# A two-layer kernel whose expert pairs begin one slot earlier, with four more result buffers and some work of the slots in other places

### What does this kernel compute?

```python
def _L1_ffn_ref(hidden_states, W_A, W_B, W_up, W_down):
    x = hidden_states.reshape(-1, orig_shape[-1])
    gate_hidden = jnp.einsum('nh,erh->ner', x, W_A)
    scores = jnp.sqrt(jnp.sum(gate_hidden * gate_hidden, axis=-1))
    topk_scores, topk_idx = jax.lax.top_k(scores, K)        # K = 2 of 8
    topk_w = jax.nn.softmax(topk_scores, axis=-1)
    w_full = jnp.sum(jax.nn.one_hot(topk_idx, num_experts) * topk_w[..., None], axis=1)
    g = jnp.einsum('ner,efr->nef', gate_hidden, W_B)
    up = jnp.einsum('nh,efh->nef', x, W_up)
    y = jnp.einsum('nef,ehf->neh', jax.nn.silu(g) * up, W_down)
    out = jnp.einsum('neh,ne->nh', y, w_full)
...
x = x + _L1_attn_ref(xn, ...) + _L1_ffn_ref(xn, ...)
```

### What does the change do?

The first pair stands in slot 51 instead of 52, so that the program has 89 slots instead of 90. The ring of result buffers has thirteen instead of nine, the four new ones in another place of the arena. VectorE's product of pairs 1 to 11 stands at the head of its slot instead of behind the residual, bias and attention steps. All three parts of the third quarter's ranking stand in slot 51 instead of 49, 50 and 51, its places and weights one slot earlier; its scatters and stores begin in slot 54 instead of 55. The fourth quarter's scatters stay in slots 64 to 69. The last chunk's low part (normed_lo) is made one slot earlier. The first half of the results is loaded ahead of pair 35's rows instead of pair 34's, and combined from pair slot 32 on with four tokens' tiles a slot instead of from 30 with two. The remaining edits, left out here, count some events on fewer semaphores.

```diff
--- before.py
+++ after.py
@@ -76,31 +76,33 @@
 YROWS = YFIRST + 2 * T * P
 RING = 5
 RW = D + 4
-YBUFS = 9
+YBUFS = 13
+Y_LOW = 9
 PER_SLOT = 3
 COMP_AT = (1, 3, 5, 7)
 UP_HI_AT, UP_LO_AT = 3, 4
 WA_AT, WQKV_AT = 5, 7
 TANH_AT = (19, 17, 17, 15)
-WEIGH_AT = (20, 18, 18, 15)
+WEIGH_AT = (20, 18, 17, 15)
 ROOT_AT = (16, 16, 16, 14)
 ATT_B, ATT_A = 12, 14
 ATT_STEPS, ATT_PERIOD = 4, 6
 QUERY_AT, LAST_QUERY_AT = 7, 12
 ATT_ORDER = (0, 4, 1, 5, 2, 6, 3, 7)
-BACK_AT, BACK_STEP = 30, 2
-RESULTS_BEFORE = 34
+BACK_AT, BACK_STEP = 32, 4
+RESULTS_BEFORE = 35
 STORED_EARLY = 3
 W_PARTS = 4
-PAIR0 = 52
+PAIR0 = 51
 SLOTS = PAIR0 + NP + 2
 SCATTER_FROM = (33, 43, 54, 64)
-ROWS_FROM = 55
+SLOTS_AT = (17, 17, 17, 15)
+ROWS_FROM = 54
 RESULT_LAG = 1
 SCATTERS = ((1, 3, 3, 1, 1, 2, 1, 1, 3), (2, 2, 2, 3, 3, 0, 0, 2, 2))
 COUNT_BANK = (3, 3, 5, 5)
 COUNT_AT = (16, 16, 17, 14)
-RANK_AT = ((13, 14, 15),) * 3 + ((12, 13, 13),)
+RANK_AT = ((13, 14, 15),) * 2 + ((15, 15, 15), (12, 13, 13))
 TABLE_AT = ((19, 20, 21, 21),) * 3 + ((16, 17, 18, 19),)
 ARENA_WORDS = 53000
 ARENA_AT = 16640
...
@@ -332,12 +334,15 @@
         QEX = view(rI + 3072, 2, CH)
         XRB = view(rI + 4096, RING, 2, RW)
         AMT = view(rI + 4096 + RING * 2 * RW, 2, 4, P)
-        YB = view(rW + 2560, YBUFS, 2, D)
-        KTHF = view(rW + 2560 + YBUFS * 2 * D, RING, 2)
-        DEST = view(rW + 2560 + YBUFS * 2 * D + 16, NP, 2).bitcast(I32)
-        WROW = view(rW + 2560 + YBUFS * 2 * D + 16 + 2 * NP, RING, 2)
-        KTHW = view(rW + 2560 + YBUFS * 2 * D + 32 + 2 * NP, RING, 2)
-        assert 2560 + YBUFS * 2 * D + 48 + 2 * NP <= 5120 and 2 * RING <= 16
+        k0 = rW + 2560 + Y_LOW * 2 * D
+        YB_LOW = view(rW + 2560, Y_LOW, 2, D)
+        YB_HIGH = view(rG + 2048, YBUFS - Y_LOW, 2, D)
+        KTHF = view(k0, RING, 2)
+        DEST = view(k0 + 16, NP, 2).bitcast(I32)
+        WROW = view(k0 + 16 + 2 * NP, RING, 2)
+        KTHW = view(k0 + 32 + 2 * NP, RING, 2)
+        assert 2560 + Y_LOW * 2 * D + 48 + 2 * NP <= 5120 and 2 * RING <= 16
+        assert (YBUFS - Y_LOW) * 2 * D <= 1024
         assert 4096 + RING * 2 * RW + 1024 <= 6528
 
         XTH, XTL = split_view("rows", rG, 2, 2 * P)
...
@@ -591,6 +592,11 @@
 
             return 16 * sum(blocks(n) for n in range(i % YBUFS, i + 1, YBUFS))
 
+        def result_buffer(i, n):
+
+            b = i % YBUFS
+            return YB_LOW[:, b, n, :] if b < Y_LOW else YB_HIGH[:, b - Y_LOW, n, :]
+
         def last_use(end, n):
 
             return end - 1 - (end - 1 - n) % YBUFS
...
@@ -871,7 +877,7 @@
                         pool.wait_ge(y_in1, i + 1)
                     pool.indirect_dma_start(
                         out=yrows, out_offset=bass.IndirectOffsetOnAxis(ap=DEST[:, i, n:n + 1], axis=0),
-                        in_=YB[:, i % YBUFS, n, :], in_offset=None).then_inc(st_rows[i % YBUFS], 16)
+                        in_=result_buffer(i, n), in_offset=None).then_inc(st_rows[i % YBUFS], 16)
                 stored[0] += m
 
             for slot in range(SLOTS):
...
@@ -1107,7 +1113,7 @@
                 if i >= YBUFS:
                     act.wait_ge(st_rows[i % YBUFS], rows_stored(i - YBUFS))
                 for n in range(blocks(i)):
-                    ins = nc.scalar.activation(YB[:, i % YBUFS, n, :], PS[6][:, P * n:P * (n + 1)], ACT.Copy,
+                    ins = nc.scalar.activation(result_buffer(i, n), PS[6][:, P * n:P * (n + 1)], ACT.Copy,
                                                scale=WROW[:, i % RING, n:n + 1])
                 ins.then_inc(y_in1, 1)
 
...
@@ -1685,6 +1691,8 @@
                 i = slot - PAIR0
                 if 0 <= i + 1 < NP:
                     rows_lo(i + 1)
+                if 0 < i < ATT_B:
+                    product(i)
                 c = due(slot, 1)
                 if c is not None:
                     residual(c)
...
@@ -1698,22 +1706,23 @@
                 c = due(slot, 3)
                 if c is not None:
                     negated_mean(c)
-                c = due(slot, 6)
+                c = due(slot, 6 if slot <= N0 * NCH else 5)
                 if c is not None:
                     normed_lo(c)
                 if i >= 0:
                     for n, step in attention_steps(i - 1):
                         attention_step(n, step)
+                if i == 0 or ATT_B <= i < NP:
+                    product(i)
                 if 0 <= i < NP:
-                    product(i)
                     places_of(i)
                 c = due(slot, 14)
                 if c is not None:
                     key_sum(2 * c)
                     key_sum(2 * c + 1)
                     query_features(c)
-                for bt, at in enumerate(COUNT_AT):
-                    if odd_due(slot, at + 1) == bt:
+                for bt, at in enumerate(SLOTS_AT):
+                    if odd_due(slot, at) == bt:
                         slots(bt)
                 for bt, at in enumerate(WEIGH_AT):
                     if odd_due(slot, at) == bt:
```

More of the change, by code:

```diff
@@ L396, in hyena_moe_program @@
         pool_chain = sem("pool_chain")
-        edge_set = sem("edge_set")
         res_mm = sem("res_mm")
         res_out = sem("res_out")
-        bout_in = sem("bout_in")
         g_mm = sem("g_mm")
@@ L448, in hyena_moe_program @@
         xn_lo = sem("xn_lo")
-        up_hi = sem("up_hi")
-        up_lo = sem("up_lo")
         comp_mm = sem("comp_mm")
@@ L662, in _ @@
                 sp.dma_start(dst, src).then_inc(ld_w1, 16)
-            sp.wait_ge(pool_set, 2)
+            sp.wait_ge(pool_set, 3)
             for e in range(E1):
@@ L816, in _ @@
                                                       op=ALU.add)
-                    ins.then_inc(bout_in, 1)
+                    ins.then_inc(pool_set, 1)
                     pool.wait_ge(gated, NI // 2)
@@ L833, in up_lo_part @@
                 if n == 0:
-                    pool.wait_ge(up_hi, 1)
+                    pool.wait_ge(split_hi, 3)
                 es = slice(2 * n, 2 * n + 2)
                 nc.gpsimd.tensor_tensor(out=GUL[:, es, F1W:2 * F1W], in0=UP1[:, es, :],
-                                        in1=GUH[:, es, F1W:2 * F1W].bitcast(F32), op=ALU.subtract).then_inc(up_lo, 1)
+                                        in1=GUH[:, es, F1W:2 * F1W].bitcast(F32), op=ALU.subtract).then_inc(split_lo, 1)
             def root_of_norms(bt):
@@ L891, in _ @@
                 if slot == UP_LO_AT + W_PARTS:
-                    pool.wait_ge(split_hi, 3)
+                    pool.wait_ge(split_hi, 4)
                     nc.gpsimd.tensor_tensor(out=WAL[:, :, :], in0=WA1, in1=WAH[:, :, :].bitcast(F32),
@@ L895, in _ @@
                 if slot == UP_LO_AT + W_PARTS + 1:
-                    pool.wait_ge(split_hi, 4)
+                    pool.wait_ge(split_hi, 5)
                     nc.gpsimd.tensor_tensor(out=WQKVL, in0=WQKV, in1=WQKVH.bitcast(F32), op=ALU.subtract)\
@@ L1039, in prepare @@
                     act.wait_ge(ld_w1, N_W1)
-                    nc.scalar.activation(GUH[:, :, F1W:2 * F1W], UP1, ACT.Copy).then_inc(up_hi, 1)
+                    nc.scalar.activation(GUH[:, :, F1W:2 * F1W], UP1, ACT.Copy).then_inc(split_hi, 1)
                 if slot == WA_AT:
@@ L1285, in shifted @@
                                                     xn[:, first + 1:first + P].bitcast(F32))
-                ins.then_inc(edge_set, 1)
+                ins.then_inc(fill_set, 1)
             statistics(0)
@@ L1408, in residual @@
                 if j == 0:
-                    dve.wait_ge(bout_in, 1)
+                    dve.wait_ge(pool_set, 2)
                 xs = X[:, TPC * j:TPC * (j + 1), :]
@@ L1576, in key_bias @@
                 if j == 0:
-                    dve.wait_ge(pool_set, 3)
+                    dve.wait_ge(pool_set, 4)
                 if j >= 3:
@@ L1768, in project @@
                 if n == NI - 2:
-                    pe.wait_ge(edge_set, 1)
+                    pe.wait_ge(fill_set, 5)
                 if n >= 4:
@@ L1995, in turn_normed @@
                     pe.wait_ge(gw_lo, PAIRS)
-                    pe.wait_ge(up_lo, W_PARTS)
+                    pe.wait_ge(split_lo, 2 + W_PARTS)
                 for t in range(TPC):
@@ L2005, in keys_values @@
                 if n == 0:
-                    pe.wait_ge(split_lo, 4)
+                    pe.wait_ge(split_lo, 2 + W_PARTS + 2)
                 if h == 0 and j:
@@ L2025, in expert_gates @@
                 else:
-                    pe.wait_ge(split_lo, 3)
+                    pe.wait_ge(split_lo, 2 + W_PARTS + 1)
                 if n == T - TPC:
```

### What does the profiler show before the change?

How to read it: one execution, slowest core, us unless ns; L and a number is a source line. 1 busy time by engine, 2 the same in 40 slices (tenths; PEclk the granted TensorE clock), 3 DMA queues, 4 the chain that set the end, 5 groups by cost and what they waited for, 6 DMA issues and landing times.

```text
span 635.0 us, 10595 instructions
## 1 busy us (share of the span) xinstructions
PE 561.2 (88%) x3218; PEld 464.0 (73%) x3218; DVE 433.6 (68%) x1151; ACT 312.2 (49%) x623; POOL 298.3 (47%) x268
## 2 busy tenths in 40 slices
PE   5899999999989998999999999997888797897870
PEld 2879985577778676888888888775666685776760
DVE  6858998819921794345467998998777674546563
ACT  4460346764424443244586467557658344445440
POOL 5620030006571464156342548877456656666661
PEclk9999999999999999999999999999999899999995
DMA  7350031400031600333222223204122222322626
GB/s 218 133 232 34 2 132 33 91 19 2 1 133 60 221 5 11 98 88 97 77 78 78 68 70 103 63 27 144 48 65 65 69 87 69 84 77 65 212 75 227
DMA packets 48381, 54.94 MB, mean 87 GB/s; under 512 B 7029, under 2 KB 40374, under 8 KB 47271
## 3 DMA queue, kind: packets, MB, share of 16 engines
q1 hardware_dynamic: 43542, 42.99, 21.7%
q0 software_dynamic: 4320, 8.99, 4.2%
q10 hardware_dynamic: 466, 2.31, 1.7%
HBM read 36.22 MB, written 15.94 MB: 82 GB/s over the span
## 4 chain that ended last, share of the span: by engine, by line
PE 27%; issue 13%; DVE 8%; POOL 8%; ACT 6%; DMA 3%; another core or an unknown queue 1%; POOLq 0%; SPq 0%; ACTq 0%; DVEq 0%
POOL result_rows L872 5%; PE banks L1759 4%; PE banks L1761 4%; PE banks L1760 4%; PE banks L1965 3%; PE banks L1879 2%; DMA arena<-result_rows 2%; PE banks L1871 2%; PE banks L2116 2%; POOL arena L887 1%; PE banks L1892 1%; PE banks L1893 1%; DMA result_rows<-arena 1%; DVE arena L1618 1%; PE banks L1860 1%
## 5 line engine op out<-in xcount | busy, mean ns | idle before, releaser
L872 POOL DMA_INDIRECT result_rows<-arena x71 | 69.0, 972 | 38.1 <-PE banks L1761 16.9
L857 POOL DMA_INDIRECT expert_rows<-arena x64 | 63.9, 998 | 37.5 <-issue 14.7
L821 POOL TENSOR_TENSOR arena<-arena 128x512 f32<-128x512 f32 x32 | 40.8, 1275 | 86.1 <-DVE arena L1443 86.1
L887 POOL TENSOR_TENSOR arena<-arena 128x512 f32<-128x512 f32 x32 | 42.4, 1324 | 64.9 <-DVE arena L1597 64.8
L1597 DVE TENSOR_TENSOR arena<-banks,arena 128x512 f32<-128x512 f32 x48 | 33.0, 688 | 42.5 <-PE banks L1761 33.5
L1965 PEld LDWEIGHTS banks<-arena 128*128 128x128 f32 x384 | 48.8, 191 | 7.6 <-POOL arena L887 3.6
L1965 PE MATMUL banks<-arena 128*128 128x128 f32 x384 | 51.6, 277 | 2.5 <-POOL arena L887 1.5
L1871 PE MATMUL banks<-arena 128*128 128x512 f32 x96 | 50.5, 608 | 2.4 <-DVE arena L1443 1.1
L1879 PEld LDWEIGHTS banks<-arena 128*128 128x128 f32 x256 | 33.0, 191 | 19.0 <-POOL arena L821 14.4
L1159 ACT ACTIVATE arena<-banks 128x512 f32<-128x512 f32 x48 | 28.8, 599 | 36.2 <-PE banks L1761 30.0
L2116 PE MATMUL banks<-arena 128*128 x284 | 39.3, 282 | 7.7 <-ACT arena L1110 3.8
(11 more groups left out here) (277 smaller groups left out, 1628.7 us busy)
## 6 DMA issues: line engine op xcount, KB each, us to landing
arena<-expert_weights SPq DMA_DIRECT2D x64, 128.0 KB, 3.4
arena<-expert_rows SPq DMA_DIRECT2D x71, 66.0 KB
arena<-in_x SPq DMA_DIRECT2D x8, 512.0 KB, 6.8
arena<-result_rows SPq DMA_DIRECT2D x8, 512.0 KB
arena<-in_dft_f SPq DMA_DIRECT2D x1, 2048.0 KB, 8.7
normed_hi<-xnt_hi SPq DMA_DIRECT2D x1, 2048.0 KB, 6.6
normed_lo<-xnt_lo SPq DMA_DIRECT2D x1, 2048.0 KB, 11.1
arena<-in_dft_i SPq DMA_DIRECT2D x1, 2048.0 KB, 7.7
```

What stands on the lines that cost most here:

```text
L821: nc.gpsimd.tensor_tensor(out=T1[:, q % 3, :], in0=T1[:, q % 3, :], in1=T2[:, q % 2, :], op=ALU.add).then_inc(y_in, 1)
L857: pool.indirect_dma_start(out=xrows, out_offset=bass.IndirectOffsetOnAxis(ap=SLOT[:, k, t:t + 1], axis=0), in_=XNF[:, t, :], in_offset=Non ...
L872: pool.indirect_dma_start(out=yrows, out_offset=bass.IndirectOffsetOnAxis(ap=DEST[:, i, n:n + 1], axis=0), in_=YB[:, i % YBUFS, n, :], in_ ...
L887: nc.gpsimd.tensor_tensor(out=AM0[slot % 2], in0=AM0[slot % 2], in1=WB0[:, m, :], op=ALU.mult).then_inc(weighted, 1)
```

### How fast was the old version?

| | us |
| --- | --- |
| median of 3 runs | 637.68 |
| lowest and highest | 636.85, 638.35 |
| the profiled execution's own time | 637.03 |
| its span in the profile | 635.0 |
| PE busy | 561.2 (88%) |
| VectorE (DVE) busy | 433.6 (68%) |
| ScalarE (ACT) busy | 312.2 (49%) |
| GpSimd (POOL) busy | 298.3 (47%) |
| GpSimd stores of results, 71 | 69.0 busy, 38.1 idle before them |
| GpSimd scatters of rows, 64 | 63.9 busy, 37.5 idle before them |

### What was predicted before the run?

No single bound: whichever engine closes a slot last sets its length. Buffers minus 2, slot minus 2, product minus 1, later combination 0, last quarter plus 2: minus 3 us, 637.7 to 634.7 us, range 631.0 to 638.6.

### Faster or slower?

Run time went up by 1.9%.

The changed kernel is slower: 652.45 us against 640.04 us on the same chips (medians of ten runs each), a ratio of 1.0187, 95% interval 1.0148 to 1.0226. Runs of one and the same kernel lie up to 1.6% apart here, so that only ratios to the kernel before on the same chip are compared. The profiled execution took 650.66 us, with a span of 648.8 us.

A forecast was written before the change was run, and what follows sets the result against it.

The forecast's parts named there:

- "minus 2 us" for the slot taken away: Slot 51: pair 0 there fills two idle us of TensorE, while the bunched ranking loads VectorE; minus 2 us.
- "minus 1 us" for products at the head of their slot: Pairs 1 to 11: the product ahead of other VectorE work lets the next pair's matmuls start sooner; minus 1 us.
- plus 2 us: Last quarter: pair 20, transposed in slot 70 instead of 71, waits for the row of the last scatter; plus 2 us.
- "Minus 2 us": Slots 64 to 70: thirteen result buffers instead of nine shorten ScalarE's wait ahead of pair 14's copy; minus 2 us.
- The way to end slower: Pair 20's wait costs 4.6 us, lowers TensorE's clock, and VectorE's full slot 51 gives back the slot: about 640 us; slower 0.14.

### Why was the prediction wrong?

It forecast 634.7 us, 3 us less than before, and the kernel took 12 us more. The whole loss comes with the first pair's earlier slot: with the pairs put back to slot 52 and all else of the change kept, the ratio to the kernel before was 1.0003 (0.9969 to 1.0037) instead of 1.0187. It lies mainly in two places where an earlier pair meets something that did not move with it. (A slot is a stage of the program that every engine goes through in its own order; the pairs of blocks follow each other slot by slot.)

**The main cause, before pair 4.** From the first gate matmul of pair 0 to that of pair 4 the kernel before took 16.9 us, the changed one 24.6. Two things in slot 51 stand in front of the first products, in which VectorE multiplies a pair's Silu by its up result. On ScalarE, pair 0's Silu comes behind the last chunk's normalisation (1.65 us, after a wait) and a table load of 1.28 us, so that it ran at 443.68 us against 444.43 before, although pair 0's matmuls had moved. On VectorE, the third quarter's ranking, 5.3 us in one slot, stands between the products of pairs 0 and 1. In the trace the next pair's matmuls wait for these products: TensorE stood 3.26 us for the first and 2.30 us behind the ranking, and then its granted clock was 0.69 over 11 us, half speed for much of it: a pair's eight down matmuls took 2.07 us there and 1.06 at full clock. These are two locks on one chain, and opening one does not help much: with the ranking spread over three slots the stretch was 22.6 us, with the Silu put first 22.3, with both 18.2 and the clock back at full speed in pairs 2 and 3. Both together brought the time from 1.0187 to 1.0117 of the kernel before, some 4.5 us of its 640, and where the last quarter's rows were needed a pair later as well, from 1.0143 to 1.0027, some 7.4 us.

The step of the prediction that failed here is "minus 2 us" for the slot taken away. In its place pair 0 started 1.6 us sooner and the stretch behind it grew by 7.7 us, so that pair 4 started 6 us later. The term was read from TensorE's idle 2 us of the old slot 51 and VectorE's busy 3.66 of 3.76 us. Busy shares don't say where a chain runs. The gain of an earlier matmul exists only if what consumes it is earlier too, and the order of ScalarE's slot, which is in the code, said that the Silu would not be. The bunched ranking was named, and counted as load on VectorE; it was its place between two products that cost. The "minus 1 us" for products at the head of their slot did not show in the time either. Up to pair 12 TensorE's waits for these products came to 2.3 us after the change and 3.9 before, not counting the 3.26 us for pair 0's product, which the change leaves in its place; but from pair 4 to pair 12 it took 39.9 us before, 41.7 after the change and 41.3 with pair 0 back in slot 52.

**The last quarter's rows.** The prediction had the mechanism right and the size wrong: plus 2 us, for 5 us from the last scatter's issue to the transpose that uses its row. It was 6.45 us, TensorE stood 5.23, and the step from pair 18 to pair 19 was 9.0 us where the kernel with pairs from slot 52 had 4.5. Opening the last quarter one pair later cut the wait to 2.09 us and took 2.8 us off by the ratios; on top of the Silu and the spread ranking it took the ratio from 1.0117 to 1.0027, some 6 us. The intervals of these last two ratios together leave anything from 2 to 9 us for that. Sending the same scatters four to a slot did not do it, since that lengthened the slots that it was to shorten.

With all three edits (the Silu first, the ranking spread, the last quarter opened a pair later) 1.7 us are left of the 12, in an interval that includes none. What is left behind pair 21 has a place but no cause: the step from pair 32 to pair 33 took 7.0 to 7.9 us in every kernel with pair 0 in slot 51 and three scatters a slot, and 4.2 to 4.6 before the change, with pair 0 in slot 52 and with four scatters a slot. In the changed kernel ScalarE and VectorE both stood in it, for something the profile can't name (their timelines):

```profile
608.83 0.62 ACT L1116 ACTIVATE arena<-banks,arena 128x128 f32<-128x128 f32 x2 [3.29 <-remote]
```

```profile
610.75 0.42 DVE L1616 TENSOR_TENSOR rows_lo<-banks,rows_hi 128x256 fp32r<-128x256 f32 x1 [4.66 <-issue]
```

Two other steps of 6.9 to 7.7 us, in slots 56 and 62, are in every kernel, before the change too, and so no part of the loss; what makes them long stays open as well.

**The buffers.** "Minus 2 us": the wait of 5.08 us ahead of pair 14's result copy is gone. With pair 0 back in slot 52, where the pairs meet the same slots as before the change, pairs 12 to 18 took 32.3 us instead of 35.3, 2.2 of it in the two steps behind that copy (9.5 instead of 11.7). The term fits, though the buffers were never run alone. In that kernel it was paid back before pair 4, where TensorE stood 2.42 us behind the bunched ranking: 19.5 us instead of 16.9 from pair 0 to pair 4.

The way to end slower that the prediction named, this wait with a lower clock and a full VectorE, was in the main the way it went, though the slot was lost by the order in front of the products and not by a full VectorE, which was busy 9.79 of the 14.50 us. It put the time at 640 us, 5 above the forecast of 634.7, where the measured ratio stands for 15.

On the table load, the Trainium skill (ScalarE: Activation LUTs, What ACT_TABLE_LOAD costs) gives 1283 ns for the load and 1380 ns for a drain with it. The 1.28 us agree. The drain does not show here: the load began 0.01 us after the normalisation ended, and the Silu 0.02 us after the load.

The Trainium skill (TensorE: Matmul & The Clock Gate, Architectural detail: the array is 16× 32×32, not 1× 128×128) calls the queues of ScalarE and VectorE strict FIFO. By that rule an early Silu can't pass the normalisation ahead of it. The trace agrees: pair 0's matmuls were issued from 438.89 us on, and the Silu ran at 443.68, right behind what stood ahead of it in the program; put ahead of the normalisation in the program, it ran at 441.37.

### What carries over to other kernels?

Before a stage is moved ahead by a slot, follow its first item through every engine in program order and mark what stands ahead of it there; idle time of an engine is of no use to an item that sits behind a waiting instruction. List as well what did not move: here the last quarter's scatters kept their slots, and against pairs that came a slot sooner this made a wait of 5 us. And where two locks guard one chain, undoing each alone can show next to nothing; undo both before either is cleared.

### What did the runs show of the hardware?

Short waits of TensorE cost more than themselves here. In slots 51 and 52 it stood 3.26 and 2.30 us, and from about 454 to 460 us it ran at the lower of its two levels, 1.2 instead of 2.4 GHz. Where the Silu went first, the ranking was spread and the last quarter opened a pair later, neither wait was there and the clock stayed at 1.00 over the same stretch. With the Silu alone put first, the wait ahead of pair 1 shrank to 0.94 us and only the one of 2.31 us was left; the lower level came all the same, from about 454 to 460 us. The eight down matmuls at 456.79 took 2.07 us, and the eight at 462.02, at full clock, 1.06. Behind the wait of 5.23 us at pair 20 the clock was at the lower level as well: the gate matmuls began every 0.43 us instead of every 0.23.

From the issue of an indirect store to the transpose of the rows, through HBM and back, it took 6.45 us, more than a slot of 4.6 us. In the three other kernels in which TensorE waited 5.2 to 5.4 us for the same rows it was 6.4 to 6.5 us.
